# Shared gate and up products as three fp32r products, with the split of tokens and weights moved

### What is the reference?

```python
h = _layernorm(x) * (1 + ca) + sa
x = x + ga * attention(h)
h = _layernorm(x) * (1 + cb) + sb
x = x + gb * ffn(h)

def ffn(x):                                  # N = 4096 tokens, D = 128
    logits = x_flat @ router_w.T
    top_vals, top_idx = jax.lax.top_k(logits, 2)
    top_w = jax.nn.softmax(top_vals, axis=-1)
    ...
    g = jnp.einsum('nd,edh->enh', x_flat, wg)    # routed: e = 7; shared: e = 1
    u = jnp.einsum('nd,edh->enh', x_flat, wu)
    h = jax.nn.silu(g) * u
    return jnp.einsum('enh,ehd->end', h, wd)
```

### Which lines change?

Six things are changed.

1. The shared gate and up weights and the token block are split into a high and a low fp32r part, and each shared product becomes three fp32r products of 512 columns. ScalarE makes the high parts, VectorE the low ones: the weights in the third turn of attention, the tokens of each block during the block before.
2. The loop over blocks 2 to 7 is written out.
3. Routed weight splits (14 on each engine) are done in blocks 3 to 7, up to three in a block, and none after the last block. Before, two were done in each of the blocks 2 to 7 and two behind them.
4. ScalarE waited for all three routed weight loads before block 2. Now it waits for gate and up alone, before the first weight split in block 3; the down weights are waited for by TensorE ahead of the routed stage.
5. SyncE issues the loads of the first two groups of rows before it waits for the weight splits, and the copy of the first group's weights waits for the last token split, not for the last up product.
6. To make room, the pads are written as ids and a broadcast zero row (14 DMAs where there were 7), one spare row slot of `x_all` goes, the raw shared weights land in `act_g`, and some semaphores are merged.

```diff
# SyncE
-            for dst, src in ((s_gate[:, :], a["sw_gate"][0]), (s_up[:, :], a["sw_up"][0]),
+            sp.wait_ge(s["rwT_done"], 1)
+            for dst, src in ((act_g[0][:, :], a["sw_gate"][0]), (act_g[1][:, :], a["sw_up"][0]),
...
-            sp.wait_ge(s["w_low"], 2 * EXPERTS)
-            sp.wait_ge(s["su_done"], PAIRS * CHUNKS)
-            load_weights(0)
-
             for k in range(TOP):
                 sp.wait_ge(s[f"scattered{k}"], DMA * TOK_TILES)
-            sp.wait_ge(s["padded"], DMA * EXPERTS)
+            sp.wait_ge(s["padded"], 2 * DMA * EXPERTS)
             sp.wait_ge(s["pads_stored"], 2 * DMA)
             for k in range(2):
                 load_rows(k, k)
+            sp.wait_ge(s["w_low"], 2 * EXPERTS)
+            sp.wait_ge(s["split_low"], 2 + PAIRS)
+            load_weights(0)
             load_weights(1)
# VectorE
+            def tokens_low(g, par):
+                dve.wait_ge(s["split_high"], g + 3)
+                dve.tensor_tensor(tok_s[par][:, 1, :], h2T[:, bass.ds(g, 1), :].rearrange("p i t -> p (i t)"),
+                                  tok_s[par][:, 0, :].bitcast(F32), ALU.subtract).then_inc(s["split_low"], 1)
...
             shared_add(0, 0)
-            each_block(dve, shared_split)
-            for k, w in enumerate((w_gate, w_up)):
-                weight_low(EXPERTS - 1, k, w)
+            for g in range(TAIL_BLOCKS, PAIRS):
+                par = g % 2
+                for c in range(CHUNKS):
+                    shared_hidden(g, c, par)
+                    if c == 0:
+                        shared_add(g - 1, 1 - par)
+                    if c == 2 and g + 1 < PAIRS:
+                        tokens_low(g + 1, 1 - par)
+                    split_part(g, c)
# ScalarE
+            def tokens_high(g, par):
+                act.wait_ge(s["h2c_free"], DMA * (g + 2))
+                if not (isinstance(g, int) and g < 2):
+                    act.wait_ge(s["su_done"], CHUNKS * (g - 1))
+                act.activation(tok_s[par][:, 0, :], h2T[:, bass.ds(g, 1), :].rearrange("p i t -> p (i t)"), ACT.Copy)\
+                   .then_inc(s["split_high"], 1)
...
-            act.wait_ge(s["ew_loaded"], 3 * DMA)
-            each_block(act, shared)
-            for w in (w_gate, w_up):
-                weight_high(EXPERTS - 1, w)
+            for g in range(TAIL_BLOCKS, PAIRS):
+                for c in range(CHUNKS):
+                    shared_silu(g, c)
+                    if c == 1 and g + 1 < PAIRS:
+                        tokens_high(g + 1, 1 - g % 2)
+                    split_part(g, c)              # the first one waits for ew_loaded, 2 * DMA
# TensorE
+            def three_products(bank, w, tok):
+                for n, (zw, zx) in enumerate(((0, 0), (0, 1), (1, 0))):
+                    last = pe.matmul(bank, w[:, zw, :], tok[:, zx, :], start=(n == 0), stop=(n == 2))
+                return last
...
-                    pe.wait_ge(s["h2c_free"], DMA * (g + 2))
+                    pe.wait_ge(s["split_low"], g + 3)
...
-                pe.matmul(s_gate_ps[c % 2], s_gate[:, c * P:c * P + P], tok, start=True, stop=True).then_inc(s["sg_done"], 1)
+                three_products(s_gate_ps[c % 2], s_gate[:, :, c * P:c * P + P], tok_s[par]).then_inc(s["sg_done"], 1)
...
-                pe.matmul(s_up_ps[c % 2], s_up[:, c * P:c * P + P], tok, start=True, stop=True).then_inc(s["su_done"], 1)
+                three_products(s_up_ps[c % 2], s_up[:, :, c * P:c * P + P], tok_s[par]).then_inc(s["su_done"], 1)
...
-            pe.wait_ge(s["ew_loaded"], 3 * DMA)
+            pe.wait_ge(s["sw_loaded"], 4 * DMA)
```

More of the change, by code:

```diff
@@ L90, in program @@
         b_fold = {n: sb("bfold_" + n, [P, 1]) for n in "qk"}
-        x_all = sb("x_all", [P, 2, PAIRS + 1, 2, ROW])
+        x_all = sb("x_all", [P, 2, PAIRS, 2, ROW])
         x2 = sb("x2", [P, B, 2 * D])
@@ L127, in program @@
         pad_columns = sb("pad_columns", [P, SPARE_TILES, ROW - D])
-        pad_tiles = sb("pad_tiles", [P, PAD_TILES, ROW])
+        pad_ids = sb("pad_ids", [P, PAD_TILES, ROW - D])
         region_lo = sb("region_lo", [P, EXPERTS])
@@ L153, in program @@
         gb_bc = sb("gb_bc", [P, B, D])
-        s_gate = sb("s_gate", [D, HIDDEN])
-        s_up = sb("s_up", [D, HIDDEN])
+        s_gate = sb("s_gate", [D, 2, HIDDEN], F32R)
+        s_up = sb("s_up", [D, 2, HIDDEN], F32R)
         s_down = sb("s_down", [P, CHUNKS, D])
@@ L201, in program @@
         hid_s = [shared_only.enter_context(nc.sbuf_tensor(f"hid_s{k}", [P, CHUNKS, PT], F32)) for k in range(2)]
+        shared_only.enter_context(nc.sbuf_tensor("tok_gap", [P, 256], F32))
+        tok_s = [shared_only.enter_context(nc.sbuf_tensor(f"tok_s{k}", [D, 2, PT], F32R)) for k in (1, 0)][::-1]
         shared_only.close()
@@ L205, in program @@
         rowsT = [sb(f"rowsT{k}", [P, 2, GROUP], F32R) for k in range(2)]
-        sb("hid_space", [P, 2 * CHUNKS * PT - 2 * CHUNKS * GROUP - 4 * GROUP])
+        sb("hid_space", [P, 2 * CHUNKS * PT + 4 * PT + 256 - 2 * CHUNKS * GROUP - 4 * GROUP])
         gated = sb("gated", [P, TILES, D])
@@ L240, in program @@
         ps_b = psum("ps_b", [P, 512])
-        names = """ident_set const_set dve_set pool_set w_loaded c_loaded x_first x_loaded x2_loaded b_loaded filled act_set
+        names = """ident_set dve_set pool_set w_loaded c_loaded x_first x_loaded x2_loaded b_loaded filled act_set
             c_exped c_chain ct_done ct_copied mod_done mod_chain mods_ready tr_done tr_copied fold_done fold_copied bfold_done bfold_copied
@@ L247, in program @@
             s_done exp_done pv_done o_copied ot_done rec_done z_done zt_done zt_copied y_done y_copied bk_done x2_done
-            r_loaded rwT_done rwT_copied gb_chain gb_stored gb_loaded sw_loaded ew_loaded consts2 pads_set pads_stored
+            split_high split_low rwT_done rwT_copied gb_chain gb_stored gb_loaded sw_loaded ew_loaded consts2 pads_set pads_stored
             stat2_chain aggr2_done guess2_chain newton2_step rstd2_done stat2_done xh2_centred xh2_done t2_done h2c_copied h2c_free
@@ L299, in program @@
         W_ALL = DMA * (len(W_NAMES) + 2)
-        B_ALL = DMA * (len(B_NAMES) + 3)
+        B_ALL = DMA * (len(B_NAMES) + 4)
         class Pair:
@@ L348, in early_mx, with split_no @@
             return ps_s[:, :, :, :] if c % 2 else mx_bank
[L350 to L354, removed]
+        SPLIT_FROM = TAIL_BLOCKS + 1
+        def split_no(g, c):
+            n = (g - SPLIT_FROM) * 3 + (0, None, 1, 2)[c] if g >= SPLIT_FROM and c != 1 else None
+            return n if n is not None and n < 2 * EXPERTS else None
         def exists(p, k):
@@ L404, in _ @@
             sp.dma_start(vvb_bc[:, :], a["vv_b"].rearrange("(u o) -> u o", u=1).broadcast_to([P, P])).then_inc(s["b_loaded"], DMA)
-            sp.dma_start(r_in[:, :], a["router_w"]).then_inc(s["r_loaded"], DMA)
+            sp.dma_start(r_in[:, :], a["router_w"]).then_inc(s["b_loaded"], DMA)
             for h in range(2):
                 load_x(h, 2, PAIRS, 2)
-            for h in range(2):
-                load_x(h, PAIRS, PAIRS + 1, PAIRS - 1)
             def restack(p):
@@ L463, in pad_expert @@
                 row = sp.value_load(pad_at[0:1, e:e + 1], min_val=0, max_val=EXPERTS * REGION - GROUP)
-                sp.dma_start(rows_sorted[bass.ds(row, GROUP), :].rearrange("(m p) d -> p m d", p=P),
-                             pad_tiles[:, GROUP_TILES * e:GROUP_TILES * e + GROUP_TILES, :]).then_inc(s["padded"], DMA)
+                pads = rows_sorted[bass.ds(row, GROUP), :].rearrange("(m p) d -> p m d", p=P)
+                sp.dma_start(pads[:, :, D:ROW], pad_ids[:, GROUP_TILES * e:GROUP_TILES * e + GROUP_TILES, :]).then_inc(s["padded"], DMA)
+                sp.dma_start(pads[:, :, 0:D], pad_row[:, :].rearrange("p (u d) -> p u d", u=1).broadcast_to([P, GROUP_TILES, D]))\
+                  .then_inc(s["padded"], DMA)
             def expert(j):
@@ L546, in _ @@
                 pool.wait_ge(s["pool_set"], 2 * k + 2)
-            pool.memset(threes[:, :], 1.5).then_inc(s["const_set"], 1)
-            pool.wait_ge(s["const_set"], 1)
+            pool.memset(threes[:, :], 1.5).then_inc(s["pool_set"], 1)
+            pool.wait_ge(s["pool_set"], 5)
             def normalise(n):
@@ L578, in _ @@
             pool.memset(pad_columns[:, :, :], 0.0).then_inc(s["consts2"], 1)
-            pool.memset(pad_tiles[:, :, :], 0.0).then_inc(s["consts2"], 1)
+            pool.memset(pad_ids[:, :, :], 0.0).then_inc(s["consts2"], 1)
             pool.memset(h2c[:, :], 0.0).then_inc(s["h2c_free"], DMA)
@@ L602, in _ @@
                 .then_inc(s["pads_set"], 1)
-            pool.iota(pad_tiles[:, :, ID_COL].bitcast(I32), pattern=[[P, PAD_TILES]], base=PLACES, channel_multiplier=1)\
+            pool.iota(pad_ids[:, :, ID_COL - D].bitcast(I32), pattern=[[P, PAD_TILES]], base=PLACES, channel_multiplier=1)\
                 .then_inc(s["pads_set"], 1)
@@ L951, in route, with shared_low @@
```

(74 more changed lines are left out.)

### What did one profiled run look like?

The page is one execution under the profiler, slowest core; times in us unless marked ns, Lnnn a source line. Parts: engine busy times, 40 slices in busy tenths (PEclk is TensorE's granted clock), DMA queues, the critical chain, the costliest instruction groups (busy, mean ns, idle before and its releaser), DMA issues.

```text
span 549.4 us, 11136 instructions
## 1 busy us (share of the span) xinstructions
PE 478.6 (87%) x3494; PEld 361.5 (66%) x3495; DVE 331.7 (60%) x842; ACT 221.7 (40%) x376; POOL 230.5 (42%) x420
## 2 busy tenths in 40 slices
PE   3747999999999999986899968999999999999800
PEld 3434555556565565564556748999999999999800
DVE  5487877778888883664454453444445454444337
ACT  3214666575756677540443322333333333333200
POOL 8604315443776567845650000444334443334410
PEclk9977999999999999999799998999999999999955
DMA  3844330342314112169410027667777777777177
GB/s 101 254 166 163 117 121 6 116 139 80 118 66 142 36 60 99 49 221 312 82 39 0 0 97 268 241 249 281 266 269 268 268 268 272 281 267 262 70 229 241
DMA packets 55544, 90.45 MB, mean 165 GB/s; under 512 B 6795, under 2 KB 32962, under 8 KB 55362
## 3 DMA queue, kind: packets, MB, share of 16 engines
q1 hardware_dynamic: 44662, 70.28, 36.4%
q0 software_dynamic: 4736, 10.05, 6.1%
q10 hardware_dynamic: 6112, 9.71, 5.3%
HBM read 21.98 MB, written 13.08 MB: 64 GB/s over the span
## 4 chain that ended last, share of the span: by engine, by line
PE 73%; DVE 11%; DMA 6%; issue 3%; ACT 2%; POOL 1%; SPq 1%; ACTq 0%; POOLq 0%; DVEq 0%
PE ps_b L1864 12%; PE ps_mx L1836 10%; PE ps_s L1836 10%; PE ps_o L1609 9%; DVE mx L770 4%; DMA w_down<-in_L_ffn_w_down_dram 4%; PE ps_mx L1559 4%; PE ps_s L1774 3%; PE ps_mx L1762 2%; PE ps_mx L1765 2%; PE ps_s L1590 2%; PE ps_o L1762 2%; PE ps_o L1765 2%; PE ps_o L1828 2%; PE ps_a L1534 2%
## 5 line engine op out<-in xcount | busy, mean ns | idle before, releaser
L701 POOL DMA_INDIRECT results<-x_all x76 | 73.4, 966 | 166.1 <-DVE x_all L1226 154.0
L1467 ACT ACTIVATE act_g<-ps_mx 128x512 f32<-128x512 f32 x76 | 45.5, 598 | 113.5 <-PE ps_mx L1836 112.6
L1220 DVE TENSOR_TENSOR hid<-act_g,ps_s 128x512 f32<-128x512 f32 x76 | 52.2, 687 | 64.3 <-PE ps_s L1836 64.3
L770 DVE TENSOR_REDUCE mx<-ps_mx 128x4 f32<-128x1024 f32 x60 | 73.1, 1218 | 15.7 <-PE ps_mx L1559 15.7
L1311 ACT ACTIVATE probs<-ps_s 128x1024 f32<-128x1024 f32 x64 | 65.4, 1022 | 39.5 <-PE ps_s L1590 39.0
L1864 PE MATMUL ps_b<-w_down,hid 128*128 x608 | 74.2, 275 | 0.9 <-DVE x_all L1226 0.9
L647 POOL DMA_INDIRECT rows_sorted<-x_all,pos x64 | 63.4, 991 | 23.9 <-issue 16.6
L1836 PE MATMUL ps_mx<-rowsT,h2T 128*128 128x256 f32 x456 | 71.4, 293 | 2.1 <-DVE rowsT L1213 2.1
L1864 PEld LDWEIGHTS ps_b<-w_down,hid 128*128 128x128 f32 x608 | 70.9, 192 | 1.1 <-issue 1.1
L1609 PE MATMUL ps_o<-probs,V 128*32 128x256 f32 x512 | 68.8, 388 | 0.0
L1836 PE MATMUL ps_s<-rowsT,h2T 128*128 128x256 f32 x456 | 68.0, 285 | 0.0
(11 more groups left out here) (267 smaller groups left out, 708.5 us busy)
## 6 DMA issues: line engine op xcount, KB each, us to landing
h2T<-w_gate SPq DMA_DIRECT2D x38, 512.0 KB
h2T<-w_up SPq DMA_DIRECT2D x38, 512.0 KB
x_all<-rows_sorted SPq DMA_DIRECT2D x38, 130.0 KB, 2.2
QS<-split_q_hi SPq DMA_DIRECT2D x14, 256.0 KB
KS<-split_k_hi SPq DMA_DIRECT2D x14, 256.0 KB
x<-in_L_attn_x_dram SPq DMA_DIRECT2D x1, 2048.0 KB, 8.2
h2T<-h2c SPq DMA_DIRECT2D x8, 256.0 KB, 2.3
y_in<-results SPq DMA_DIRECT2D x4, 512.0 KB, 8.8
```

The costliest lines, as they stand in the source:

```text
L701: pool.indirect_dma_start(results, bass.IndirectOffsetOnAxis(ap=rows_in[k][:, m, ID_COL:ID_COL + 1].bitcast(U32), axis=0), y_rows[k][:, m, ...
L770: dve.tensor_reduce(mx[h][:, c // 2, :].rearrange("p (e g) -> p e g", e=2)[:, :, 2 * (c % 2):2 * (c % 2) + 2], bank, AX.X, ALU.max)\
L1220: dve.tensor_tensor(hid[par][:, 2 * h:2 * h + 2, :].rearrange("p c t -> p (c t)"), act_g[h][:, :], up_ps[h], ALU.mult)\
L1467: act.activation(act_g[h][:, :], gate_ps[h], ACT.Silu).then_inc(s["silu_done"], 1)
```

### What were the times without the change?

| | |
|---|---|
| median of the runs | 553.11 us |
| the profiled execution's own time | 551.15 us |
| its span in the profile | 549.4 us |
| PE busy | 478.6 us (87%), mean granted clock 0.951 |
| PE weight loads busy | 361.5 us (66%) |
| VectorE (DVE) busy | 331.7 us (60%) |
| ScalarE (ACT) busy | 221.7 us (40%) |
| GpSimd (POOL) busy | 230.5 us (42%) |
| share of PE in the chain that ended last | 73% |
| share of DMA in that chain | 6% |

### Faster or slower?

The kernel now needs 3.2% less time.

The kernel after takes 535.61 us (median of four runs, 532.1 to 537.15); four runs of the kernel before gave 552.44 us. The ratio is 0.9678, with a 95% interval of 0.9651 to 0.9705: 3.2% faster, about 17 us. The profiled execution took 532.1 us, with a span of 530.4 us against 549.4; it was the shortest of the four, so the two traces differ by 19 us, 2 us more than the medians. One later execution of the kernel after (540.6 us, 1.7% above its fastest) counts as slow and is left out of that run's ratio, but not of its median.

The account below looks back on a forecast made before the run. The shared blocks were taken as bound by TensorE, but for two waits at their ends. Terms: 9 + 8 - 1.5 + 1.5 + 3.2 + 2 - 1, about 21 us, so 532 us, range 525 to 539.

Parts of the forecast that it names:

- The wait: ScalarE's wait for the routed down weights before block 2: going on about 7 us earlier, some 2 us of clock, 9 us.
- The product: Shared blocks: three fp32r products of 512 columns take 0.68 us against 0.87; 8 us over 44 products after the wait.
- What VectorE gives back in the blocks: Shared blocks: VectorE has ten operations of 0.69 us per 9 us block, the token split late; 1.5 us taken back.
- The first two blocks: First two shared blocks: 16 products save 3 us, of which 1.5 counted, since routing on VectorE sets the end.
- The hand-over: From the last up product to the landing of the rows, 7.6 us: with rows and weights early, 3.2 us go.
- The clock at the routed start: First routed products, at a low clock before (1.65 against 0.72 us for six): with the pause short, about 2 us go.
- One us lost in attention: Attention: the splits added there cost about 1 us.

### Why was the prediction right, and which terms were off?

The forecast was 532 us, 21 us faster, between 525 and 539. Measured were 535.6 us, 17 us faster by medians; two traces differ by 19 us. The direction, the range and the order of the terms held; the steps that failed are named below.

The main cause of the outcome is one wait. Before shared block 2 ScalarE stood for all three routed weight loads, though it reads only two of them there. The three, issued within 1.3 us of each other and 5.5 MB together, landed after 10.0, 15.1 and 21.8 us, w_down last, at 260.9 us. VectorE was done with routing at 255.3 us and then had nothing to do for 8 us. The last 2.4 of these 8 us came behind the landing: ScalarE still had to load its table for silu (1.28 us) and to compute the silu (0.60 us). In the new kernel the table load falls into a time in which ScalarE is idle. With that wait alone moved, the old kernel went from 553.7 to 542.7 us; with it put back alone, the new one went from 535.6 to 541.7 us. The second cause is the cheaper products, 5.3 us by medians (float32 products in the new kernel: 541.0 against 535.7 us) and 6.5 us between two traces. The third is the early load of the rows: alone in the old kernel it brought 4 us. The three add up to 15 to 20 us by medians, each uncertain by about 2 us, against 17 measured.

- **The wait, forecast 7 us of pause and 2 us of clock.** Right in both. With the wait alone moved, the product behind it started 6.8 us earlier, and in the new kernel 7.15; the first products had taken 2.07 and 1.71 us at half clock where 0.86 us is the price at full clock, 2.1 us more. With the wait alone moved the last up product ended 8.9 us earlier, which is the two together. The Trainium skill, in "TensorE: Matmul & The Clock Gate", section "What's actually happening", names the two levels 1.2 and 2.4 GHz and says that activity releases the lower one; the traces agree, 0.50 and 1.00 in the granted clock.
- **The product, forecast 0.68 us for three fp32r ones against 0.87.** Right: six take 1.36 us, 0.227 each, worth 7.9 us over the 44 products behind the wait. The Trainium skill, in the same page, section "Wait — 56ns, not 53.3ns?", gives 215.7 ns from start to start for back-to-back matmuls of 512 columns at the upper level; fp32r came within 6% of it.
- **What VectorE gives back in the blocks, forecast 1.5 us.** Too small. The stretch takes 50.15 us where 44 products of 0.68 us and five down products of 3.57 make 47.8, so 2.4 us are lost. A block period is 9.38 us instead of 9.0, because VectorE makes the token split (the low part of the next block's tokens) only behind its third hidden product (silu times up), and the first product of the next block starts when that split is through. VectorE's operations take 0.69 us each; the Trainium skill, in "VectorE: DVE Perf Modes", section "The TRN2 errata", gives a formula for float32 tensor-tensor operations that comes to 691 ns at 512 elements, and the trace agrees.
- **The first two blocks, forecast 1.5 us.** This step failed. The products there got cheaper by 3 us, but VectorE's routing sets the end there, and it ended at 255.4 us instead of 255.3. The forecast had named VectorE as the limit there and still counted half of the saving, and it put the cost of the new splits elsewhere, in attention. With float32 products in the new kernel routing ended at 256.3 and 256.0 us in two traces. So, counted from the end of attention, the cheaper products brought 0.7 to 1.0 us, and the new work around them took 0.8 to 1.2 us, 0.6 of it one more token split on VectorE. What TensorE saved became waits for VectorE (2.2 us before the first down product, where it had been 1.4).
- **The hand-over, forecast 3.2 us.** Mis-sized: from the last up product to the first routed one 2.5 us went (9.35 to 6.87 us), in the new kernel and with the early row loads alone. The new last wait was overlooked: the turn (transpose) of the first rows also waits until VectorE has taken the last down product out of PSUM, so it starts 0.83 us after that product ends.
- **The clock at the routed start, forecast 2 us because the pause is shorter.** The size held in the profiled execution, 2.15 us, but the reason failed. The same pause of 6.8 to 6.9 us was followed by full clock in that trace (0.72 us for six products) and in both with float32 products, and by the low clock in three others: the new kernel with the long wait back, the old one with early rows, and the new kernel run again (1.28, 1.19 to 1.46, and 1.28 us). It is a gain of some executions and not of all, so that it came out at 2 us in the profiled one was luck; it can be a part of the 2 us between traces and medians. Why the clock fell in some and not in others stays open.
- **One us lost in attention.** Not there: attention ends at 223.3 us in both traces. The cost of the new splits came behind it, as told under the first two blocks.

By stretches of the two traces: up to the product behind the wait 7.15 us came where 7.5 were forecast, in the blocks 7.65 where 8.5, at the hand-over 2.5 where 3.2, and at the routed start 2.15 where 2; the rest of the kernel took 0.4 us more, for which nothing was forecast.

### What carries over to other kernels?

Look at a wait for several loads before the arithmetic: which of the loads does the next instruction need? Here splitting one such wait was worth as much as the rewrite of 64 products, or more. A saving on one engine counts only where that engine ends the stretch: of what the cheaper product saves on TensorE about 5.7 of 8 us arrived in the later blocks, and 0.7 to 1.0 of 3 us in the two that end with routing on another engine. Before an engine stands at a wait, let it do what does not depend on it: here a table load of 1.28 us was added to the pause only because it stood behind the wait (no run moved it alone). And where a pause is closed, look for the next wait behind it before the whole pause is booked as a gain.

### What did the runs show of the hardware?

The clock after a pause is not fixed by the pause. One kernel, unchanged, ran its first routed products at 0.72 us for six in one execution and at 1.28 us in another, after the same 6.9 us, in which TensorE was busy for 4.25 us both times. The start of attention varies too: the granted clock from 49 to 56 us was 1.00 in one execution and 0.50 in the other, and the latter issued the routed weights 5.3 us later, of which 3.0 us arose even before, in projections at half clock. Over six executions of that kernel the mean granted clock went from 0.961 at 531.4 us to 0.947 at 540.6 us. The Trainium skill, in "TensorE: Matmul & The Clock Gate", section "What's actually happening", says that the monitor runs on its own time and does not start anew with the kernel; that fits a clock that differs between executions of one program, though no run here tests it. In practice, two traces should be compared from a common event in the middle of the program and not by their spans: the old kernel with early rows has a span of 549.0 us against 549.4, and counted from the issue of the routed weights (241.84 and 239.05 us) it is 3.2 us shorter.
